# The second layer of a soft mixture of experts: its low half as a matmul of its own into the output's region, with the loads and the first stage rearranged

## The chip, the cores and the metric

The kernel runs on one core of a Trainium2 chip. The metric is the device time of one execution in microseconds (us), the median of several runs. A profile of one execution gives the durations used below.

## The reference

A small vision transformer block on 8 images of 64 tokens (512 tokens in all), 192 channels: a patch embedding, one attention layer, and a soft mixture of 32 experts with 32 slots each:

```python
h = _L0_tok_ref(x, L0_tok_W, L0_tok_b)                   # einsum over 768 inputs, + b
h = h + _L0_attn_ref(_layernorm(h, axis=-1), ...)        # softmax(q k) v, one head of 192
h = h + _L0_ffn_ref(_layernorm(h, axis=-1), ...)

# _L0_ffn_ref: E, S, H = 32, 32, 768
logits = jnp.einsum('bld,des->bles', xn, phin)
d_w = jax.nn.softmax(logits, axis=-1)
c_w = jax.nn.softmax(logits.reshape(b, l, E * S), axis=-1)
slots = jnp.einsum('bld,bles->besd', xn, d_w)
h = jax.nn.gelu(jnp.einsum('besd,edh->besh', slots, w1) + b1[:, None, :], approximate=False)
eo = jnp.einsum('besh,ehd->besd', h, w2) + b2[:, None, :]
return jnp.einsum('bkd,blk->bld', eo.reshape(b, E * S, d), c_w)
```

## The kernel before

Each engine has its own program, and semaphores order them. There are two stages.

**The head** (up to about 51 us) loads the inputs, computes the tokens, the attention and the logits of the experts. In it each engine's steps stand in an order written out by hand: `turns` sorts the pairs (time, step) of all step lists by their times and issues them in that order; an engine that waits in one step holds all later ones. t counts four tiles of 128 tokens. `tok` (PE, six products per tile) needs the tokens of tile t and the token weights; `stats1` (DVE) adds the bias `rb` and takes the layer norm's statistics; `phi_squares` (ACT) needs `phi`; `phi_sums` (DVE) and `phi_pow` (POOL) follow it. `w1_first` and `w2_first` on POOL split the first experts' weights. At the end come the maxima of the experts' logits (`far_max`, `less_far_max`, `token_max` on DVE; `far_exps`, `expert_max` on ACT) and the first group's slots (`slots_first` on PE, `slots_hi_first` on ACT, `slots_lo_first` on DVE), of which an expert's OWN quarter can be taken ahead of the REST.

The loads of the head are issued by SP in this order: attention weights (`wat`, `watC`), token weights (`wtk`), tokens 0, bias (`rb`, the same 192 numbers to each of 128 partitions), tokens 1, `phi`, scale (`scl`), tokens 2 and 3, then four experts' weights. Before the first load lands PE runs WARM_UP = 10 matmuls on a tile of ones (L808), each recorded as two instructions, as every fp32 matmul here is.

**The experts** go in 8 groups of 4, each group as two pairs (u = 0, 1). Both layers run in fp32r, with each operand x split as hi (x rounded to fp32r) + lo (x - hi), so that three products hi*hi, hi*lo, lo*hi stand for one. ACT makes the hi parts of w1 and w2 (`w1_split` L389, `w2_split` L394), DVE the lo parts (L565, L570). `f1_pair` (PE) is the first layer for both experts of a pair, 256 columns an instruction: products `w1h` with `xABh`, `w1h` with `xABl`, `w1l` with `xABh` for each of six tiles (L982), and the same for the remaining 64 channels (L998), where two instructions run beside each other. Its second half waits for the outputs of the pair before. ACT takes the gelu (`hf`, L407), DVE and ACT split it as `hh` and `hl` (L580, L583, L414).

`f2(e, u, second, r)` (PE) is the second layer for one expert and one half r of its 256 rows: for each of six tiles t of the hidden size

```python
mm(bank[:, 0:2 * D], hh[:, par, t, rows], w2s[:, par, t, :], start=(t == 0), stop=False)
x = mm(bank[:, 0:D], hl[:, par, t, rows], w2s[:, par, t, 0:D], start=False, stop=(t == HT - 1))
```

`w2s` holds hi and lo of w2 side by side, so the first (L1041) has 384 columns and leaves hh*w2h in columns 0 to 191 and hh*w2l in 192 to 383 of the bank; the second (L1042) has 192 columns and adds hl*w2h to the first half. The second operand of `mm`, here `hh` or `hl`, is the one that is loaded into the array (LDWEIGHTS, engine PEld). To end it, ACT copies columns 192 to 383 to `eol` (`low_copy`, L520), DVE adds `eol` to columns 0 to 191 into `eot` (`add_low`, L763) and SP sends `eot` to `eog` by DMA (L262), from which `combine` (PE, L1057) takes the weighted sum over slots, once a group. `eo_add` counts the additions and frees banks, `eol` and `eot`. `slots(j + 1)` (PE, L940) makes the next group's slots between the second layers of the second pair; ACT and DVE split them (`slots_hi` L420, `slots_lo` L599), and the next `f1_pair` waits for `sl_lo`.

At the end PE does the last group's outputs, `combine(NG - 2)`, `output_bias` (L1085: four fp32 matmuls of the experts' weights `gateT`, 32 rows, with b2), and `combine(NG - 1)`; DVE finishes and SP stores.

Of the kernel before, what the change touches and what calls it, by code (L numbers as in the profile page):

```python
# [11 lines left out]
F32 = mybir.dt.float32  # L12
# [5 lines left out]
P = 128  # L18
# [13 lines left out]
WARM_UP = 10  # L32
# [11 lines left out]
ALL, OWN, REST = slice(0, EG * S), slice(0, S), slice(S, EG * S)  # L44
FIRST_SLOTS = (((1, ALL), (0, OWN), (2, OWN), (3, OWN)), ((0, REST), (2, REST), (3, REST)))
# [3 lines left out]
def vit_block(nc, xT, wtokT, tokbias, wattnA, wattnC, phi, scale, b2, wts, out):  # L49
# [3 lines left out]
    with ctx:  # L53
# [3 lines left out]
        def sem(name):  # L57
# [14 lines left out]
        eol = sb("eol", [P, 2, D])  # L72
# [6 lines left out]
        gateT = sb("gateT", [E, NT * P])  # L79
# [9 lines left out]
        rb = sb("rb", [P, D])  # L89
# [4 lines left out]
        phT = sb("phT", [P, PT, D])  # L94
        scl = sb("scl", [P, 1])
        b2s = sb("b2s", [E, D])
# [23 lines left out]
        wtk = eog[:, 0:PK, :]  # L120
# [19 lines left out]
        wtok_in, bias_in, attn_in, phi_in, scl_in, b2_in = (  # L140
            sem(n) for n in ("wtok_in", "bias_in", "attn_in", "phi_in", "scl_in", "b2_in"))
# [24 lines left out]
        f2_bank, eo_cp, eo_add = (sem(n) for n in ("f2_bank", "eo_cp", "eo_add"))  # L166
# [67 lines left out]
        def _(sp):  # L234
# [3 lines left out]
            sp.dma_start(wat[:, :], wattnA).then_inc(attn_in, 16)  # L238
            sp.dma_start(watC[:, :], wattnC).then_inc(attn_in, 16)
            sp.dma_start(wtk, wtokT).then_inc(wtok_in, 16)  # L240
            tokens_in(0)
            sp.dma_start(rb[:, :], tokbias.partition_broadcast(P)).then_inc(bias_in, 16)
            tokens_in(1)
            sp.dma_start(phT[:, :, :], phi).then_inc(phi_in, 16)
            sp.dma_start(scl[:, :], scale.partition_broadcast(P)).then_inc(scl_in, 16)
            tokens_in(2)
            tokens_in(3)
# [4 lines left out]
            def body(j, first, last):  # L252
                for i in range(EG):
                    e = j * EG + i
                    for r in range(2):


                        sp.wait_ge(eo_add, e * 2 + (r + 1))
                        if i == 0 and r == 0 and not last:
                            wait(sp, comb, j)  # L260
                        at = S * i + SB * r
                        sp.dma_start((eog_last if last else eog)[at:at + SB, :, :], eot[:, 2 * (i % 2) + r, :]).then_inc(eo_in[i], 16)  # L262
# [15 lines left out]
        def _(pool):  # L278
# [10 lines left out]
            def phi_pow(_):  # L289
# [3 lines left out]
                pool.wait_ge(scl_in, 16)  # L293
# [43 lines left out]
            pool.wait_ge(tE_up, NT)  # L337
# [17 lines left out]
        def _(act):  # L355
# [66 lines left out]
            def slots_hi_first(part):  # L422

                for k, (q, n) in enumerate(FIRST_SLOTS[part]):
                    x = (xABh, xCh)[q // 2]
                    act.wait_ge(sl_mm, q + 1)
                    if part:
                        act.wait_ge(sl_lo, k + 2)
# [64 lines left out]
            def expert_max(t):  # L493
                act.wait_ge(nM_up, t + 1)
                nc.scalar.activation(tE[:, t, :], mE[:, t, :], ACT.Exp, bias=nM[:, t:t + 1]).then_inc(tE_up, 1)

            def gelu_table(_):
# [8 lines left out]
                  (expert_max, (44.9, 53.0, 53.3, 55.9,)), (slots_hi_first, (51.2, 54.5,)), (gelu_table, (57.4,)),  # L506
                  (lambda e: w1_split(e, e, e, 0), (18.3, 33.6,)), (lambda e: w2_split(e, e, e, 0), (36.7, 41.0,)))

            def body(j, first, last):
                for u in range(2):  # L510
# [4 lines left out]
                    def low_copy(second, r):  # L515
# [3 lines left out]
                        wait(act, eo_add, e * 2 + (r - 1))  # L519
                        nc.scalar.activation(eol[:, r, :], f2_bank_of(u, second, r)[:, D:2 * D],  # L520
# [6 lines left out]
                    low_copy(0, 0)  # L527
                    if more:
                        w1_split(a + 3, 1, nxt + 1, grp)
                    low_copy(0, 1)  # L530
                    if u == 1 and not last:
                        slots_hi(j + 1)
                    if last and u == 0:
                        act.wait_ge(gT_mm, 1)
                        nc.scalar.activation(gateT[:, :], R[0:E, 4, :], ACT.Copy).then_inc(gT_up, 1)
# [7 lines left out]
                    low_copy(1, 0)  # L543
                    low_copy(1, 1)
# [6 lines left out]
        def _(dve):  # L551
# [58 lines left out]
            def stats1(t):  # L610

                if t == 0:
                    dve.wait_ge(bias_in, 16)
# [118 lines left out]
            def totals():  # L732

                dve.wait_ge(tE_up, NT)
                link(nc.vector.tensor_tensor(uE[:, :, :], sE[:, :, :], tE[:, :, :], ALU.mult))
                link(nc.vector.tensor_reduce(uS[:, :], uE[:, :, :], AX.X, ALU.add))
# [8 lines left out]
                  (less_far_max, (42.2, 48.4, 51.4, 54.9,)), (token_max, (43.7, 51.1, 51.2, 54.7,)),  # L745
# [3 lines left out]
            def body(j, first, last):  # L749
                for u in range(2):  # L750
# [24 lines left out]
                    add_low(0, 0)  # L775
                    if more:
                        w1_split(a + 3, 1, nxt + 1, grp)
                    add_low(0, 1)
# [23 lines left out]
        def _(pe):  # L802
# [20 lines left out]
            def fold_vo(_):  # L823
# [332 lines left out]
```

## Time and profile before

| | us |
|---|---|
| median of 3 runs | 319.04 (318.97 to 320.19) |
| the profiled execution | 318.56 |
| its span in the profile | 316.7 |
| PE busy in the span | 302.6 |
| DVE / ACT / POOL busy | 250.0 / 227.0 / 61.2 |

The profiled execution's time is 1.9 us more than its span: what lies ahead of the first and behind the last recorded instruction. The engines are PE (TensorE matmul), PEld (its weight load, beside PE), DVE (VectorE), ACT (ScalarE), POOL (GpSimd) and SP (SyncE, whose queue issues the DMAs). A PE row's duration runs to a modelled end that overlaps the next instruction, so the distance between two starts tells what an instruction costs in a row of many.

### The profile page before, as it was taken

How to read it: one execution, taken by the hardware profiler on the slowest of the kernel's cores; microseconds unless marked ns; L12 is line 12 of the kernel's file. 1: busy time of each engine (PE TensorE's matmuls, PEld its weight loads, DVE VectorE, ACT ScalarE, POOL GpSimd, SP SyncE). 2: the span in 40 equal slices, each digit the busy share in tenths (PEclk: the TensorE clock that was granted, in tenths of full speed). 3: DMA queues.
4: the chain of work that ended last, by engine and by line, in shares of the span. 5: the costliest groups of instructions: out<-in, count | busy, mean ns of one | idle time of the engine just before them, and what ended most of it. 6: DMA issues, size and time to landing. Idle time of an engine off the chain costs nothing.

```text
span 316.7 us, 7617 instructions
## 1 busy us (share of the span) xinstructions
PE 302.6 (96%) x2606; PEld 281.6 (89%) x2606; DVE 250.0 (79%) x432; ACT 227.0 (72%) x496; POOL 61.2 (19%) x107
## 2 busy tenths in 40 slices
PE   8998989899999999999999999999999999999995
PEld 8888657799899988998999899999999999999994
DVE  0446888798977997699788978897879787979751
ACT  1387957969686968678767877787779686958830
POOL 1171870106000600060005000510042003300000
PEclk9999999999999999999999999999999999999998
DMA  7892000038554648382829191919191919182111
GB/s 207 358 413 87 1 2 0 2 94 257 175 177 150 201 107 245 87 263 61 290 52 297 36 312 36 313 27 317 29 310 31 279 66 296 52 272 77 42 37 62
DMA packets 20432, 48.45 MB, mean 153 GB/s; under 512 B 2397, under 2 KB 11261, under 8 KB 20414
## 3 DMA queue, kind: packets, MB, share of 16 engines
q1 hardware_dynamic: 20414, 48.21, 48.0%
q8 instruction: 11, 0.18, 0.3%
q14 instruction: 7, 0.06, 0.1%
HBM read 41.51 MB, written 0.39 MB: 132 GB/s over the span
## 4 chain that ended last, share of the span: by engine, by line
PE 51%; DVE 13%; ACT 13%; issue 12%; DMA 5%; POOL 4%; SPq 1%; DVEq 0%; ACTq 0%
PE R L982 15%; PE R L1041 14%; PE R L998 7%; ACT hf L407 7%; PE R L1042 6%; PE Y L1057 4%; DMA pe_exp<-xT_dram 3%; DVE xCl L599 3%; POOL w1l L318 2%; DVE xABl L599 2%; DVE hl L583 2%; DVE w1l L565 2%; DMA eog<-eot 2%; ACT hh L414 2%; DVE eot L763 1%
## 5 line engine op out<-in xcount | busy, mean ns | idle before, releaser
L1041 PE MATMUL R<-w2s,hh 128*128 128x384 f32 x384 | 113.9, 364 | 1.5 <-DVE eot L763 0.9
L1042 PE MATMUL R<-w2s,hl 128*128 128x192 f32 x384 | 96.2, 251 | 0.0
L407 ACT ACTIVATE hf<-R,raw 128x256 f32<-128x256 f32 x192 | 74.0, 504 | 28.5 <-PE R L998 28.5
L1041 PEld LDWEIGHTS R<-w2s,hh 128*128 128x128 f32 x384 | 72.1, 188 | 5.1 <-issue 4.4
L1042 PEld LDWEIGHTS R<-w2s,hl 128*128 128x128 f32 x384 | 73.3, 191 | 0.0
L583 DVE TENSOR_TENSOR hl<-hf,hh 128x512 fp32r<-128x512 f32 x96 | 67.1, 726 | 2.1
L982 PE MATMUL R<-xABh,w1h 128*128 128x256 f32 x192 | 56.8, 296 | 1.9 <-DVE xCl L599 1.6
L982 PE MATMUL R<-xABl,w1h 128*128 128x256 f32 x192 | 54.2, 282 | 0.0
L982 PE MATMUL R<-xABh,w1l 128*128 128x256 f32 x192 | 54.1, 282 | 0.0
L308 POOL TENSOR_TENSOR dwn<-pe_exp,rE 128x128 f32 (+1 forms) x32 | 18.2, 593 | 180.9 <-DVE rE L702 177.7
L570 DVE TENSOR_TENSOR w2s<-raw,w2s 128x1152 fp32r<-128x1152 f32 x30 | 40.6, 1353 | 9.9 <-ACT w2s L394 9.9
L580 DVE CAST hh<-hf 128x512 fp32r<-128x512 f32 x64 | 31.6, 493 | 16.7 <-ACT hf L407 16.7
L520 ACT ACTIVATE eol<-R 128x192 f32<-128x192 f32 x64 | 22.7, 357 | 28.5 <-PE R L1042 27.7
L565 DVE TENSOR_TENSOR w1l<-raw,w1h 128x1152 fp32r<-128x1152 f32 x30 | 40.5, 1349 | 1.7 <-ACT w1h L389 1.7
L982 PEld LDWEIGHTS R<-xABh,w1h 128*128 128x128 f32 x192 | 36.4, 190 | 5.8 <-DVE xCl L599 2.2
L389 ACT ACTIVATE w1h<-raw 128x1152 fp32r<-128x1152 f32 x32 | 39.3, 1227 | 0.0
L394 ACT ACTIVATE w2s<-raw 128x1152 fp32r<-128x1152 f32 x32 | 37.4, 1170 | 0.0
L982 PEld LDWEIGHTS R<-xABh,w1l 128*128 128x128 f32 x192 | 36.6, 190 | 0.0
L982 PEld LDWEIGHTS R<-xABl,w1h 128*128 128x128 f32 x192 | 36.5, 190 | 0.0
L998 PE MATMUL R<-xCh,w1h 64*128 64x256 f32 x192 | 28.9, 297 | 1.5 <-issue 1.5
L998 PE MATMUL R<-xCl,w1h 64*128 64x256 f32 x192 | 27.2, 279 | 0.0
L998 PE MATMUL R<-xCh,w1l 64*128 64x256 f32 x192 | 27.1, 278 | 0.0
(180 smaller groups left out, 433.5 us busy)
## 6 DMA issues: line engine op xcount, KB each, us to landing
raw<-wts_dram SPq DMA_DIRECT2D x32, 579.0 KB, 5.9
raw<-wts_dram SPq DMA_DIRECT2D x32, 576.0 KB, 4.1
eog<-eot SPq DMA_DIRECT2D x56, 96.0 KB, 3.0
pe_exp<-xT_dram SPq DMA_DIRECT2D x4, 384.0 KB, 9.1
phT<-phi_dram SPq DMA_DIRECT2D x1, 768.0 KB, 9.8
phT<-eot SPq DMA_DIRECT2D x8, 96.0 KB, 2.8
eog<-wtokT_dram SPq DMA_DIRECT2D x1, 576.0 KB, 5.1
wat<-wattnA_dram SPq DMA_DIRECT2D x1, 385.5 KB
```

The source lines that it names most:

```text
L389: nc.scalar.activation(w1h[:, par, :], raw[:, slot, 0:W1], ACT.Copy).then_inc(w1_hi, 1)
L394: nc.scalar.activation(w2s[:, par, :, 0:D], raw[:, slot, W1:W1 + W2].rearrange("p (t d) -> p t d", t=HT), ACT.Copy).then_inc(w2_hi, 1)
L407: g = nc.scalar.activation(hf[:, at:at + ROWS], f1_bank_of(slot // 2, par, k)[:, m * ROWS:(m + 1) * ROWS], ACT.Gelu, bias=raw[:, slot, W1 ...
L520: nc.scalar.activation(eol[:, r, :], f2_bank_of(u, second, r)[:, D:2 * D], ACT.Copy).then_inc(eo_cp, 1)
L565: nc.vector.tensor_tensor(w1l[:, par, :], raw[:, slot, 0:W1], w1h[:, par, :].bitcast(F32), ALU.subtract).then_inc(w1_lo, 1)
L570: nc.vector.tensor_tensor(w2s[:, par, :, D:2 * D], raw[:, slot, W1:W1 + W2].rearrange("p (t d) -> p t d", t=HT), w2s[:, par, :, 0:D].bitca ...
L580: nc.vector.tensor_copy(hh[:, par, 2 * k:2 * k + 2, :], hidden(par, k)).then_inc(h_hi, 1)
L583: nc.vector.tensor_tensor(hl[:, par, 2 * k:2 * k + 2, :], hidden(par, k), hh[:, par, 2 * k:2 * k + 2, :].bitcast(F32), ALU.subtract).then_ ...
L982: y = mm(tile_of(second, t), w[:, second, c], x[:, slot, :], start=(not second and p == 0 and t % 2 == 0), stop=(second == 1 and p == 2), ...
L998: y = mm(tile_of(second, t), w[rows, second, c], x[rows, slot, :], start=(second == 1 and p == 0 and t in BANK_FIRST), stop=(second == 0 a ...
L1041: mm(bank[:, 0:2 * D], hh[:, par, t, rows], w2s[:, par, t, :], start=(t == 0), stop=False)
L1042: x = mm(bank[:, 0:D], hl[:, par, t, rows], w2s[:, par, t, 0:D], start=False, stop=(t == HT - 1))
```

## The change

- **Second layer.** Each tile t now takes three matmuls of 192 columns, hh*w2h, hh*w2l, hl*w2h, all into columns 0 to 191 of the bank. ACT alone copies the sum to `eot` (`outputs`, in the places of `low_copy`), and waits itself for the earlier DMA from the same quarter of `eot`. `eol`, `add_low` and `eo_add` are gone; all that waited for `eo_add` waits for `eo_cp`. `sums_of` on DVE goes ahead of the last `w2_split`.
- **Loads.** The attention weights come in two parts, keys and queries first (`attn_in`), values and outputs behind (`vo_in`). The bias is a seventh row block of the token weights' load, the scale a last column of `phi`'s, and `phi` comes behind tokens 2 instead of behind tokens 1. WARM_UP is 4.
- **End of the head.** `token_max` and `expert_max` run once for all four tiles; the first slots take OWN of all four quarters first, then the REST of quarters 2, 3, 0, 1; `f1_pair` of the first pair waits in three steps.
- **Output bias.** b2 and the weights are split in hi and lo and stacked in 96 rows, so that `output_bias` is one fp32r matmul per tile; DVE makes the parts in `totals`.

The diff, cut to its core:

```diff
-WARM_UP = 10
+WARM_UP = 4
...
-ALL, OWN, REST = slice(0, EG * S), slice(0, S), slice(S, EG * S)
-FIRST_SLOTS = (((1, ALL), (0, OWN), (2, OWN), (3, OWN)), ((0, REST), (2, REST), (3, REST)))
+OWN, REST = slice(0, S), slice(S, EG * S)
+FIRST_SLOTS = (((0, OWN), (1, OWN), (2, OWN), (3, OWN)), ((2, REST), (3, REST), (0, REST), (1, REST)))
...
-        eol = sb("eol", [P, 2, D])
...
-        gateT = sb("gateT", [E, NT * P])
+        gateT = sb("gateT", [3 * E, NT * P], F32R)
...
+        b2s = sb("b2s", [3 * E, D])
+        b2r = sb("b2r", [3 * E, D], F32R)
+        uR = sb("uR", [P, NT, 3 * E], F32R)
...
-        wtk = eog[:, 0:PK, :]
+        wtk, rb = eog[:, 0:PK, :], eog[:, PK, :]
+        phT = phi_in_rows[:, 0:PT * D].rearrange("p (c d) -> p c d", c=PT)
+        scl = phi_in_rows[:, PT * D:]
...
-            sp.dma_start(wat[:, :], wattnA).then_inc(attn_in, 16)
-            sp.dma_start(watC[:, :], wattnC).then_inc(attn_in, 16)
-            sp.dma_start(wtk, wtokT).then_inc(wtok_in, 16)
+            for part, done in ((slice(0, VC), attn_in), (slice(VC, None), vo_in)):
+                sp.dma_start(wat[:, part], wattnA[:, part]).then_inc(done, 16)
+                sp.dma_start(watC[:, part], wattnC[:, part]).then_inc(done, 16)
+            sp.dma_start(eog[:, 0:PK + 1, :], wtokT).then_inc(wtok_in, 16)
             tokens_in(0)
-            sp.dma_start(rb[:, :], tokbias.partition_broadcast(P)).then_inc(bias_in, 16)
             tokens_in(1)
-            sp.dma_start(phT[:, :, :], phi).then_inc(phi_in, 16)
-            sp.dma_start(scl[:, :], scale.partition_broadcast(P)).then_inc(scl_in, 16)
             tokens_in(2)
+            sp.dma_start(phi_in_rows[:, :], phi).then_inc(phi_in, 16)
             tokens_in(3)
...
-                        sp.wait_ge(eo_add, e * 2 + (r + 1))
+                        sp.wait_ge(eo_cp, e * 2 + (r + 1))
...
-                pool.wait_ge(scl_in, 16)
+                pool.wait_ge(phi_in, 16)
...
-            pool.wait_ge(tE_up, NT)
+            pool.wait_ge(tE_up, 1)
...
-                        act.wait_ge(sl_lo, k + 2)
+                        act.wait_ge(sl_lo, min(k + 3, 4))
...
-            def expert_max(t):
-                act.wait_ge(nM_up, t + 1)
-                nc.scalar.activation(tE[:, t, :], mE[:, t, :], ACT.Exp, bias=nM[:, t:t + 1]).then_inc(tE_up, 1)
+            def expert_max(_):
+                act.wait_ge(nM_up, 1)
+                nc.scalar.activation(tE[:, :, :], tE[:, :, :], ACT.Exp).then_inc(tE_up, 1)
...
-                  (expert_max, (44.9, 53.0, 53.3, 55.9,)), (slots_hi_first, (51.2, 54.5,)), (gelu_table, (57.4,)),
+                  (expert_max, (56.3,)), (slots_hi_first, (51.2, 53.4,)), (gelu_table, (57.4,)),
...
-                    def low_copy(second, r):
+                    def outputs(second, r):
 
                         e = a + second
                         act.wait_ge(f2_bank, e * 2 + (r + 1))
-                        wait(act, eo_add, e * 2 + (r - 1))
-                        nc.scalar.activation(eol[:, r, :], f2_bank_of(u, second, r)[:, D:2 * D],
+                        if u == 1:
+                            act.wait_ge(eo_in[second], j * EO_IN + EO_IN)
+                        elif not first:
+                            act.wait_ge(eo_in[2 + second], j * EO_IN)
+                        nc.scalar.activation(eot[:, 2 * second + r, :], f2_bank_of(u, second, r)[:, 0:D],
                                              ACT.Copy).then_inc(eo_cp, 1)
...
-                    low_copy(0, 0)
+                    outputs(0, 0)
...
-                    dve.wait_ge(bias_in, 16)
+                    dve.wait_ge(wtok_in, 16)
...
-            def token_max(t):
-
-                dve.wait_ge(far_mx, t + 1)
-                dve.wait_ge(lgm_up, t + 1)
-                nc.vector.tensor_reduce(nM[:, t:t + 1], mE[:, t, :], AX.X, ALU.max, negate=True).then_inc(nM_up, 1)
+            def token_max(_):
+
+                dve.wait_ge(far_mx, NT)
+                dve.wait_ge(lgm_up, NT)
+                link(nc.vector.tensor_reduce(nM[:, :], mE[:, :, :], AX.X, ALU.max))
+                nc.vector.tensor_tensor(tE[:, :, :], mE[:, :, :], nM[:, :].unsqueeze(2).broadcast_to([P, NT, E]),
+                                        ALU.subtract).then_inc(nM_up, 1)
...
-                dve.wait_ge(tE_up, NT)
+                dve.wait_ge(tE_up, 1)
+                dve.wait_ge(b2_in, 16)
+                link(nc.vector.tensor_copy(b2r[:, :], b2s[:, :]))
+                nc.vector.tensor_tensor(b2r[2 * E:, :], b2s[2 * E:, :], b2r[2 * E:, :].bitcast(F32), ALU.subtract)
                 link(nc.vector.tensor_tensor(uE[:, :, :], sE[:, :, :], tE[:, :, :], ALU.mult))
+                link(nc.vector.tensor_copy(uR[:, :, 0:E], uE[:, :, :]))
+                nc.vector.tensor_tensor(uR[:, :, E:2 * E], uE[:, :, :], uR[:, :, 0:E].bitcast(F32), ALU.subtract)
+                nc.vector.tensor_copy(uR[:, :, 2 * E:], uE[:, :, :]).then_inc(gate_up, 1)
...
-                  (less_far_max, (42.2, 48.4, 51.4, 54.9,)), (token_max, (43.7, 51.1, 51.2, 54.7,)),
+                  (less_far_max, (42.2, 48.4, 50.0, 54.9,)), (token_max, (55.2,)),
...
-                    def add_low(second, r):
-
-                        e = a + second
-                        dve.wait_ge(eo_cp, e * 2 + (r + 1))
-                        if u == 1:
-                            dve.wait_ge(eo_in[second], j * EO_IN + EO_IN)
-                        elif not first:
-                            dve.wait_ge(eo_in[2 + second], j * EO_IN)
-                        nc.vector.tensor_tensor(eot[:, 2 * second + r, :], f2_bank_of(u, second, r)[:, 0:D], eol[:, r, :],
-                                                ALU.add).then_inc(eo_add, 1)
...
-                    add_low(1, 0)
-                    add_low(1, 1)
+                    if u == 0 and not last:
+                        sums_of(j + 1)
                     if more:
                         w2_split(a + 3, 1, nxt + 1, grp)
-                    if u == 0 and not last:
-                        sums_of(j + 1)
...
+                pe.wait_ge(vo_in, 32)
...
-                wait(pe, eo_add, a * 2)
+                wait(pe, eo_cp, a * 2)
+                if first:
+                    pe.wait_ge(sl_lo, 4 + 2)
+                    pe.wait_ge(far_cp, 2 * NT)
+                half_rows(1)
                 if first:
                     pe.wait_ge(sl_lo, 4 + MORE)
-                    pe.wait_ge(far_cp, 2 * NT)
-                half_rows(1)
                 full_rows(1)
...
-                    pe.wait_ge(eo_add, e * 2 - (1 if u == 0 or r == 0 else 0))
+                    pe.wait_ge(eo_cp, e * 2 - (1 if u == 0 or r == 0 else 0))
                 for t in range(HT):
                     if r == 0 and t % 2 == 0:
                         pe.wait_ge(h_lo, e * 3 + (t // 2 + 1))
                     rows = slice(P * r, P * r + P)
-                    mm(bank[:, 0:2 * D], hh[:, par, t, rows], w2s[:, par, t, :], start=(t == 0), stop=False)
+                    mm(bank[:, 0:D], hh[:, par, t, rows], w2s[:, par, t, 0:D], start=(t == 0), stop=False)
+                    mm(bank[:, 0:D], hh[:, par, t, rows], w2s[:, par, t, D:2 * D], start=False, stop=False)
                     x = mm(bank[:, 0:D], hl[:, par, t, rows], w2s[:, par, t, 0:D], start=False, stop=(t == HT - 1))
...
-                    x = nc.tensor.transpose(R[0:E, 4, P * t:P * t + P], uE[:, t, :], ident[:, :])
+                    x = nc.tensor.transpose(R[0:3 * E, 4, P * t:P * t + P], uR[:, t, :].bitcast(F32), ident[:, :])
...
-                    mm(Y[:, t // 2, D * (t % 2):D * (t % 2) + D], gateT[:, P * t:P * t + P], b2s[:, :],
+                    mm(Y[:, t // 2, D * (t % 2):D * (t % 2) + D], gateT[:, P * t:P * t + P], b2r[:, :],
...
-        "wtokT": wtok,
-        "tokbias": t("L0_tok_b"),
+        "wtokT": np.concatenate([wtok, bias], axis=1),
         "wattnA": attn[:P],
         "wattnC": attn[P:],
-        "phi": t("L0_ffn_phi").reshape(D, PT, P).transpose(2, 1, 0),
-        "scale": t("L0_ffn_scale"),
-        "b2": t("L0_ffn_b2"),
+        "phi": np.concatenate([phi, scale], axis=1),
+        "b2": np.concatenate([t("L0_ffn_b2")] * 3),
```

## Rows read from the trace of the kernel before

**Rows 1.** The page: busy time, share of the span, instructions of each engine.
```profile
PE 302.6 (96%) x2606; PEld 281.6 (89%) x2606; DVE 250.0 (79%) x432; ACT 227.0 (72%) x496; POOL 61.2 (19%) x107
```
**Rows 2.** Windows: length, busy us of PE, PEld, DVE, ACT, POOL, granted clock, DMA.
```profile
4.00:6.00 2.00, 2.00 (x10) 1.85 (x9) 0.00 (x0) 0.00 (x0) 0.00 (x0) 1.00 1.01 304
...
181.80:214.10 32.30, 31.92 (x292) 30.23 (x292) 27.92 (x43) 24.56 (x50) 5.35 (x8) 1.00 0.56 170
```
**Rows 3.** Timeline of PE, first layer into second: start, duration, engine, line, operation.
```profile
204.34 0.28 PE L982 MATMUL R<-xABh,w1l 128*128 128x256 f32 x1
204.46 0.34 PE L1041 MATMUL R<-w2s,hh 128*128 128x384 f32 x1
204.64 0.25 PE L1042 MATMUL R<-w2s,hl 128*128 128x192 f32 x1
204.73 0.36 PE L1041 MATMUL R<-w2s,hh 128*128 128x384 f32 x1
204.92 0.25 PE L1042 MATMUL R<-w2s,hl 128*128 128x192 f32 x1
205.01 0.36 PE L1041 MATMUL R<-w2s,hh 128*128 128x384 f32 x1
```
**Rows 4.** Timeline of PEld in the second layer.
```profile
158.58 0.19 PEld L1041 LDWEIGHTS R<-w2s,hh 128*128 128x128 f32 x1
158.69 0.19 PEld L1042 LDWEIGHTS R<-w2s,hl 128*128 128x128 f32 x1
158.86 0.19 PEld L1041 LDWEIGHTS R<-w2s,hh 128*128 128x128 f32 x1
```
**Rows 5.** Groups of instructions by form: count, busy us, mean ns, idle before.
```profile
L982 PEld LDWEIGHTS R<-xABl,w1h 128*128 128x128 f32 x192 | 36.5, 190 | 0.0
L763 DVE TENSOR_TENSOR eot<-R,eol 128x192 f32<-128x192 f32 x64 | 21.7, 350 | 6.4 <-ACT eol L520 6.4
L520 ACT ACTIVATE eol<-R 128x192 f32<-128x192 f32 x64 | 22.7, 357 | 28.5 <-PE R L1042 27.7
```
**Rows 6.** Timeline of PE at the end of a group.
```profile
210.27 0.44 PE L1041 MATMUL R<-w2s,hh 128*128 128x384 f32 x1 [0.20 <-DVE eot L763]
...
213.67 0.25 PE L1042 MATMUL R<-w2s,hl 128*128 128x192 f32 x1
214.12 0.38 PE L982 MATMUL R<-xABh,w1h 128*128 128x256 f32 x1 [0.19 <-DVE xCl L599]
```
**Rows 7.** Waits of PE, 84 to 280 us: total us, times, longest.
```profile
PE R L982 <- DVE xCl L599: 1.6, 7, 0.3
PE R L1041 <- DVE eot L763: 0.9, 5, 0.2
```
**Rows 8.** Timeline of the head.
```profile
1.14 4.63 PE L808 MATMUL R<-ones 128*128 128x128 f32 x20 [1.14 <-POOL mhalf L281]
...
5.63 1.01 PE L812 MATMUL Y<-wat 128*128 128x193 f32 x2
...
7.81 0.49 PE L812 MATMUL R<-wat 128*128 128x192 f32 x2
...
13.43 0.36 ACT L360 ACTIVATE hf<-phT 128x192 f32<-128x192 f32 x1 [3.57 <-DMA phT<-phi_dram]
```
**Rows 9.** Timeline of the head, two later stretches.
```profile
14.47 2.22 PE L832 MATMUL R<-eog,pe_exp 128*128 128x192 f32 x12 [0.33 <-DMA pe_exp<-xT_dram]
...
18.48 1.65 POOL L291 TENSOR_TENSOR pinv<-pss,mhalf 128x8 f32<-128x8 f32 x1
```
**Rows 10.** Timeline of ACT at the head's end.
```profile
54.84 0.33 ACT L495 ACTIVATE tE<-mE,nM 128x32 f32<-128x32 f32 x1
```
**Rows 11.** Timeline of the last microseconds.
```profile
308.02 0.36 DVE L763 TENSOR_TENSOR eot<-R,eol 128x192 f32<-128x192 f32 x1 [1.35 <-ACT eol L520]
309.00 1.56 PE L1085 MATMUL Y<-b2s,gateT 32*128 32x192 f32 x8
310.50 2.97 PE L1057 MATMUL Y<-phT,xT 96*64 96x192 f32 x32
```

More of the change, by code:

```diff
@@ L43, with vit_block @@
 BANK_FIRST = (0, 2, 4)
-ALL, OWN, REST = slice(0, EG * S), slice(0, S), slice(S, EG * S)
-FIRST_SLOTS = (((1, ALL), (0, OWN), (2, OWN), (3, OWN)), ((0, REST), (2, REST), (3, REST)))
+OWN, REST = slice(0, S), slice(S, EG * S)
+FIRST_SLOTS = (((0, OWN), (1, OWN), (2, OWN), (3, OWN)), ((2, REST), (3, REST), (0, REST), (1, REST)))
 MORE = len(FIRST_SLOTS[1])
-def vit_block(nc, xT, wtokT, tokbias, wattnA, wattnC, phi, scale, b2, wts, out):
+def vit_block(nc, xT, wtokT, wattnA, wattnC, phi, b2, wts, out):
     out_v = out.rearrange("b l d -> (b l) d").rearrange("(t p) d -> p t d", p=P)
@@ L88, in vit_block @@
         v = sb("v", [P, NT, D])
-        rb = sb("rb", [P, D])
         wat = sb("wat", [P, 3 * D1 + D])
@@ L93, in vit_block @@
         gvo = sb("gvo", [P, 2, D])
-        phT = sb("phT", [P, PT, D])
-        scl = sb("scl", [P, 1])
-        b2s = sb("b2s", [E, D])
+        phi_in_rows = sb("phi_in_rows", [P, PT * D + 1])
+        b2s = sb("b2s", [3 * E, D])
+        b2r = sb("b2r", [3 * E, D], F32R)
+        uR = sb("uR", [P, NT, 3 * E], F32R)
         st = sb("st", [P, NT, 6])
@@ L136, in vit_block @@
         SLOT_BANKS = (0, 1, 2, 5)
-        wtok_in, bias_in, attn_in, phi_in, scl_in, b2_in = (
-            sem(n) for n in ("wtok_in", "bias_in", "attn_in", "phi_in", "scl_in", "b2_in"))
+        wtok_in, attn_in, vo_in, phi_in, b2_in = (
+            sem(n) for n in ("wtok_in", "attn_in", "vo_in", "phi_in", "b2_in"))
         tok_in = [sem(f"tok_in{t}") for t in range(NT)]
@@ L165, in vit_block @@
         f1_bank, gelu_bank, h_hi, h_hi1, h_lo = (sem(n) for n in ("f1_bank", "gelu_bank", "h_hi", "h_hi1", "h_lo"))
-        f2_bank, eo_cp, eo_add = (sem(n) for n in ("f2_bank", "eo_cp", "eo_add"))
+        f2_bank, eo_cp = (sem(n) for n in ("f2_bank", "eo_cp"))
         cws_up, cwT_mm, cwT_up, comb = (sem(n) for n in ("cws_up", "cwT_mm", "cwT_up", "comb"))
@@ L526, in body @@
                         w1_split(a + 2, 0, nxt, grp)
-                    low_copy(0, 0)
+                    outputs(0, 0)
                     if more:
                         w1_split(a + 3, 1, nxt + 1, grp)
-                    low_copy(0, 1)
+                    outputs(0, 1)
                     if u == 1 and not last:
@@ L534, in body @@
                         act.wait_ge(gT_mm, 1)
-                        nc.scalar.activation(gateT[:, :], R[0:E, 4, :], ACT.Copy).then_inc(gT_up, 1)
+                        nc.scalar.activation(gateT[:, :], R[0:3 * E, 4, :], ACT.Copy).then_inc(gT_up, 1)
                     if u == 0:
@@ L542, in body @@
                         w2_split(a + 2, 0, nxt, grp)
-                    low_copy(1, 0)
-                    low_copy(1, 1)
+                    outputs(1, 0)
+                    outputs(1, 1)
                     if more:
@@ L774, in body @@
                         w1_split(a + 2, 0, nxt, grp)
-                    add_low(0, 0)
                     if more:
                         w1_split(a + 3, 1, nxt + 1, grp)
-                    add_low(0, 1)
                     if u == 1 and not last:
@@ L794, in _ @@
                     dve.wait_ge(half_comb, 1)
-                    dve.wait_ge(gate_up, 1)
+                    dve.wait_ge(gate_up, 2)
                 elif t == 2:
@@ L1108, in _ @@
             combine(NG - 1, True)
-_INS = ["xT", "wtokT", "tokbias", "wattnA", "wattnC", "phi", "scale", "b2", "wts"]
+_INS = ["xT", "wtokT", "wattnA", "wattnC", "phi", "b2", "wts"]
 def kernel(**inputs):
@@ L1124 @@
     wtok = t("L0_tok_W").T.reshape(PK, P, D).transpose(1, 0, 2)
+    bias = np.broadcast_to(t("L0_tok_b"), (P, 1, D))
+    phi = t("L0_ffn_phi").reshape(D, PT, P).transpose(2, 1, 0).reshape(P, PT * D)
+    scale = np.broadcast_to(t("L0_ffn_scale").reshape(1, 1), (P, 1))
     attn = np.zeros((D1, 3 * D1 + D), np.float32)
```

## The prediction, made before the changed kernel ran

> **What bounds the kernel now.** I read the page's busy times first. PE is busy 302.6 of 316.7 us, far ahead of DVE (250.0) and ACT (227.0) [rows 1]. A busy share alone proves little, since a PE row's end is modelled and reaches over the next row. So I took the windows next: a group of four experts takes 32.3 us and PE is busy in 31.9 of them [rows 2]. Then the timeline of PE: within a group the starts follow each other evenly, with hardly a gap, and that pattern repeats eight times. Between 51 and 308 us the price of one PE instruction, counted from start to start, is therefore what sets the time. The waits view shows the exceptions: PE waits for DVE at the end of a group, 7 times for the last slots (L599) and 5 times for an addition to `eot` (L763) [rows 7]. There DVE is level with PE. The head (to 51 us) is another matter: a chain over DMA, POOL, ACT, DVE, PE in turn; the tail is PE alone.
>
> **The second layer, the large term.** For each tile t PE now issues 384 + 192 columns and will issue 192 + 192 + 192: the same columns, one instruction more, and one LDWEIGHTS more. There are 32 experts x 2 halves x 6 tiles = 384 tiles t.
>
> What a tile costs today: L1041 starts at 204.73, the next at 205.01, later ones in steps of 0.284 to 0.286; I use 0.285 us. It splits unevenly. From L1041 (384 columns) to L1042 is 0.19 to 0.20 us, from L1042 (192 columns) to L1041 only 0.09 [rows 3]. Taken at face value a matmul of 192 columns costs 0.088, three cost 0.264 and the change gains 0.021 a tile. But another row contradicts that reading. The first L1041 of this stretch comes behind a matmul of 256 columns; it lasts 0.34 and the next start comes after 0.18. Every L1041 that comes behind a 192 column matmul lasts 0.36, with 0.195 to the next start [rows 3]. The same instruction is about 0.02 us longer when its predecessor was short. Its start is stamped early and it then stands still, waiting for something that 192 columns don't cover. The weight loads say what: the LDWEIGHTS of L1041 starts at 158.58, that of L1042 at 158.69, the next of L1041 at 158.86 [rows 4]. Two loads of 128 columns follow each other by 0.11 us and no less, though the second one has nothing else to wait for. So 192 columns cost 0.088 + 0.02 = 0.108 to 0.11 us in truth, because the load beside them takes that long, and 384 columns cost 0.285 - 0.11 = 0.175.
>
> In the new order each of the three matmuls has 192 columns and a load of 128 columns beside it. I take 0.110 us for each: 0.330 a tile, 0.045 more than now, x 384 = **+17.3 us**. Lower bound: the face value, 0.264 a tile, 384 x -0.021 = -8.1 us. Upper bound: the first layer's matmuls, 256 columns with the same load beside them, follow each other by 0.12 us [rows 3]; should three in a row cost that much here too, it is 0.360 a tile, 384 x 0.075 = +28.8 us. I stay near the load's distance because it is measured in this very loop. No load is saved by `hh` standing twice in a row: the first layer takes `w1h` for two products running, and the trace has 192 loads for the second of them [rows 5]. Nor do I expect a price for writing the same PSUM columns three times running, as the first layer does that.
>
> The Trainium skill ("TensorE: Matmul & The Clock Gate", section "LDWEIGHTS (loading the stationary operand)") says that a weight load takes its column count divided by 1.2 GHz; 128 columns are then 107 ns, and this would make a tile 0.321 and the term an estimated +13.8 us. The trace agrees to 3 ns in the distance of the loads.
>
> **What DVE gives up.** 64 additions of 350 ns, 21.7 us of DVE time [rows 5]. Most of it lies beside PE and is worth nothing. What is worth something is the end of a group. From L1042 at 213.67 to L982 at 214.12 is 0.45 us where 0.09 is normal: 0.36 us in which PE waits for `slots_lo`, behind which two additions stand in DVE's order (0.7 us with their cost). It happens 7 times: -2.5 us. In front of it, PE waits 0.20 us, some 0.35 with the hidden part of the modelled end, for the addition that frees a bank behind a 1.35 us weight split (L1041 at 210.27) [rows 6]; 5 times [rows 7]: -1.8 us. The copy on ACT takes the place of that on ACT, from the same bank with the same 192 columns (357 ns [rows 5]), so ACT gains no work and frees the bank sooner. Together **-4.3 us**, between 0 and -5. If PE becomes slower by 12 x 4 x 0.045 = 2.2 us a group, DVE and ACT fall still further behind PE as bounds, and these waits can't come back. The new wait of ACT, for the DMA that read the same part of `eot` half a group (16 us) ago, is over long before, as such a DMA lands in about 3 us; if it were not, gelu would stand behind it.
>
> **The head.** The bytes ahead of tokens 2 fall by those of `phi`, 768 KB. Now `phi` is seen at 13.43 [rows 8] and tokens 2 at 14.47 [rows 9], so 1.04 us lies between loads of 384 KB; tokens 2 should come at about 12.4 and `phi` at 14.5. That makes `phi_squares` a microsecond later and holds ACT's step behind it (x1T of tile 0); but `pinv` on POOL, which starts at 18.48 [rows 9] only after the third tile's power, loses that predecessor. I get -0.3 us there. At the head's end ACT loses the four small `tE` rows, the last 0.33 us long right ahead of the last `far_exps` (54.84) [rows 10], against one later row; DVE loses four `token_max` rows for two; the second half of the first `f1_pair` can begin before all REST parts are there. I take -0.7. WARM_UP: PE's first 20 rows take 4.63 us, 0.23 each, for 128 columns; the pair of L812 takes 1.01 us at 5.63 and 0.49 at 7.81 [rows 8]. The granted clock reads 1.00 in 4 to 6 us [rows 2], but the pace is that of the lower level (1.2 GHz) and gives way to the higher (2.4 GHz) only after the warm-up and the first folds. A warm row of 192 columns costs 0.165 to 0.18 (12 in 2.22 us [rows 9]), a cold one about as much again on top. With 8 rows the warm-up ends near 3 us. The first part of the attention weights is half the bytes and lands about 4 us, so PE pauses, and up to 28 rows (16 of the folds, 12 of tile 0) may run at the lower pace: at most 28 x 0.165 = 4.6 us of PE more, of which the wait for tokens hides the larger part. **Head: -1.0 us**, between -2.5 and +2.5.
>
> **The tail.** `output_bias` is 8 rows in 1.50 us (309.00 to 310.50) [rows 11] and becomes 4 matmuls of 192 columns, about 0.5 us: -1.0. The last output must be there in time: its addition (308.02, 0.36 long) goes, so the DMA starts 0.36 sooner. DVE has five more small operations in `totals`, under the cover of four additions that go there. **-1.0 us**, between -1.4 and 0.
>
> **Sum.** 318.6 + 17.3 - 4.3 - 1.0 - 1.0 = 329.6 us against the profiled execution; the median is 0.5 above that execution, which gives 330.1. I forecast **330**.
>
> **Rivals.**
> *The weight load hides after all* (it ends faster). A 192 column matmul costs its face value 0.088: 318.6 - 8.1 - 4.3 - 2.0 = 304, and about 305 as a median. For it speaks the plain distance of the starts; against it the two durations of L1041 [rows 3] and the even 0.11 of the loads [rows 4]. It decides at a definite point: the other terms bring 6.3 us, or 16 ns a tile, so the change breaks even at 0.301 a tile, 100 ns a matmul. The Trainium skill's rule for isolated matmuls (same page, section "Back-to-back issue gap"), columns divided by 2.4 GHz and 2.5 ns, is on this side: 82.5 ns, an estimate near 298.
> *Every matmul costs 0.12*, as in the first layer: +28.8 instead of +17.3, 341.6 as a median. For it: the same form of load, the same data type, and a 256 column matmul there pays 13 ns above its columns at 2.4 GHz. Against it: the 192 column one pays no 0.12 now.
> *Matmul term as forecast, but DVE's relief buys nothing* (PE waits move to ACT, whose copies now free both bank and `eot`, behind its weight splits of 1.2 us): 334.4. In the rows PE waits for DVE's L599 and L763, not for ACT.
> *The cold start costs*: tile 0 late by 2 to 3 us on top, 333.
>
> **How the numbers follow.** Chances: forecast and its close neighbours (105 to 114 ns a matmul) 0.58; 0.12 each 0.14; relief lost or cold start 0.16; hidden load 0.09; something else that ends near no change 0.03. A change of 0.5% (1.6 us) is about what a measurement can tell. Slower by more than that holds all but the last two: 0.88; same 0.03; faster 0.09. The range leaves out the hidden load and part of the 0.12 case: low end 105 ns a matmul (+11.5) with the best head, 323; high end 339.
>
> **What the profile would show.** In the second layer, starts of 0.11 apart, 0.33 a tile, PEld rows likewise, and 1152 rows in place of 768; if they read 0.088, the first rival holds. A group of 32.3 + 2.2 - 0.6 = 33.9 us. No wait of PE for L599 from the second group on. DVE busy about 20 us less, ACT alike. `phi` later than tokens 2. L1085 with 4 rows. The prediction would be wrong if three matmuls into one region interlocked, or if a load could start before the matmul ahead of it does.

## The result, and the profile after

The changed kernel takes 329.9 us (median of 4, 328.9 to 331.1) against 319.0 before: a ratio of 1.034, 95% interval 1.029 to 1.039. The forecast was 330. The profiled execution spans 327.1 us, 10.4 more than before.

The page of the changed kernel, busy times:

```profile
PE 317.5 (97%) x2974; PEld 299.4 (92%) x2974; DVE 230.2 (70%) x372; ACT 226.7 (69%) x494; POOL 52.1 (16%) x107
```

Beside [rows 1], VectorE is 20 us less busy, ScalarE as much as before, and PE has 368 rows more: 384 in the second layer, 4 fewer in the output bias (L1085), 12 fewer in the warm-up. The windows, one group of experts (columns as in [rows 2]):

```profile
186.20:220.15 33.95, 33.95 (x342) 32.67 (x342) 25.21 (x34) 24.59 (x49) 4.02 (x8) 1.00 0.50 163
```

A group takes 33.95 us in place of 32.3, and PE is busy in all of it. Where each group loses is in the timeline of PE, at the same place as [rows 3]:

```profile
175.72 0.28 PE L979 MATMUL R<-xABh,w1l 128*128 128x256 f32 x1
175.84 0.25 PE L1040 MATMUL R<-w2s,hh 128*128 128x192 f32 x1
175.93 0.28 PE L1041 MATMUL R<-w2s,hh 128*128 128x192 f32 x1
176.05 0.27 PE L1042 MATMUL R<-w2s,hl 128*128 128x192 f32 x1
176.16 0.27 PE L1040 MATMUL R<-w2s,hh 128*128 128x192 f32 x1
176.27 0.27 PE L1041 MATMUL R<-w2s,hh 128*128 128x192 f32 x1
```

The starts of the second layer lie 0.11 to 0.12 us apart, and ten tiles (176.16 to 179.51) take 3.35 us: 0.335 a tile and 0.112 a matmul, in place of 0.285 a tile. One start is different, and it is the one to look at: the first L1040 comes behind a matmul of 256 columns, lasts 0.25 and is followed after 0.09. It is the only one here whose weights were loaded beside 256 columns. The timeline of PEld shows how the loads of the others follow each other:

```profile
177.97 0.19 PEld L1042 LDWEIGHTS R<-w2s,hl 128*128 128x128 f32 x1
178.08 0.19 PEld L1040 LDWEIGHTS R<-w2s,hh 128*128 128x128 f32 x1
178.19 0.19 PEld L1041 LDWEIGHTS R<-w2s,hh 128*128 128x128 f32 x1
```

Load after load at 0.11 us, where [rows 4] had 0.11 and 0.17 in turn. At a group's end the gap of [rows 6] has closed: from the last L1042 to the first layer is 0.11 us, not 0.45.

```profile
185.91 0.27 PE L1042 MATMUL R<-w2s,hl 128*128 128x192 f32 x1
186.02 0.30 PE L979 MATMUL R<-xABh,w1h 128*128 128x256 f32 x1
```

The waits view has no entry for PE between 84 and 290 us; both lines of [rows 7] are gone. The head:

```profile
3.62 1.01 PE L808 MATMUL Y<-wat 128*128 128x193 f32 x2 [0.40 <-DMA watC<-wattnC_dram]
...
8.27 0.84 PE L811 MATMUL R<-watC 65*65 65x192 f32 x2
...
12.48 0.36 ACT L360 ACTIVATE hf<-phi_in_rows 128x192 f32<-128x192 f32 x1 [2.78 <-DMA phi_in_rows<-phi_dram]
```

The folds begin 2 us earlier than in [rows 8], but the pair at 8.27 still lasts 0.84, the lower pace, where before the pair at 7.81 lasted 0.49. They end where they ended before. `phi` is there at 12.48, a microsecond earlier. At the end of the head, inside the first `f1_pair`, a wait of PE has become shorter. Before:

```profile
56.52 0.39 PE L998 MATMUL R<-xCh,w1h 64*128 64x256 f32 x2 [1.50 <-issue]
```

and after:

```profile
54.54 0.39 PE L995 MATMUL R<-xCh,w1h 64*128 64x256 f32 x2 [0.28 <-issue]
```

The number in brackets is PE's idle time ahead of the row. The first half of this `f1_pair` takes 5.19 us from its first matmul to that of the second half, in place of 6.42. The tail:

```profile
318.69 0.33 ACT L523 ACTIVATE eot<-R 128x192 f32<-128x192 f32 x1 [1.68 <-PE R L1042]
320.04 0.69 PE L1085 MATMUL Y<-b2r,gateT 96*128 96x192 f32 x4
320.66 3.15 PE L1057 MATMUL Y<-phi_in_rows,xT 96*64 96x192 f32 x32
322.29 1.17 PEld L1057 LDWEIGHTS Y<-phi_in_rows,xT 32*64 32x64 f32 x16 [0.46 <-DMA phi_in_rows<-eot]
```

The output bias takes 0.62 us, 0.88 less than in [rows 11]. But behind it PE now waits for the DMA of the last output.

### The profile page after: what moved, and what is told of

Same layout as the page of the kernel before. It is cut to its first block, busy times and chain, and to the rows that moved or that the text cites. A ratio compares the mean times of both kernels' runs of the same rounds, so it can differ in the third digit from the quotient of the medians.

```text
span 327.1 us, 8228 instructions
## 1 busy us (share of the span) xinstructions
PE 317.5 (97%) x2974; PEld 299.4 (92%) x2974; DVE 230.2 (70%) x372; ACT 226.7 (69%) x494; POOL 52.1 (16%) x107
## 4 chain that ended last, share of the span: by engine, by line
PE 83%; DVE 5%; POOL 4%; ACT 4%; DMA 2%; issue 1%; SPq 0%; DVEq 0%; ACTq 0%; POOLq 0%
PE R L979 21%; PE R L1040 14%; PE R L1042 13%; PE R L1041 13%; PE R L995 11%; PE R L937 4%; PE Y L1057 3%; POOL w1l L318 2%; PE R L829 1%; PE R L1077 1%; DVE pe_exp L681 1%; POOL w2s L326 1%; DMA phi_in_rows<-eot 1%; DMA watC<-wattnC_dram 1%; ACT hf L407 1%
## 5 line engine op out<-in xcount | busy, mean ns | idle before, releaser
L1040 PE MATMUL R<-w2s,hh 128*128 128x192 f32 x384 | 106.8, 278 | 0.3 <-DVE hl L586 0.3
L1041 PE MATMUL R<-w2s,hh 128*128 128x192 f32 x384 | 105.3, 274 | 0.0
L1042 PE MATMUL R<-w2s,hl 128*128 128x192 f32 x384 | 105.3, 274 | 0.0
L1040 PEld LDWEIGHTS R<-w2s,hh 128*128 128x128 f32 x384 | 73.6, 192 | 3.0 <-issue 1.7
L1042 PEld LDWEIGHTS R<-w2s,hl 128*128 128x128 f32 x384 | 73.7, 192 | 0.0
L1041 PEld LDWEIGHTS R<-w2s,hh 128*128 128x128 f32 x384 | 73.7, 192 | 0.0
L586 DVE TENSOR_TENSOR hl<-hf,hh 128x512 fp32r<-128x512 f32 x96 | 63.5, 690 | 2.8
L573 DVE TENSOR_TENSOR w2s<-raw,w2s 128x1152 fp32r<-128x1152 f32 x30 | 41.6, 1386 | 33.0 <-ACT w2s L394 32.2
L979 PE MATMUL R<-xABl,w1h 128*128 128x256 f32 x192 | 54.2, 282 | 0.0
L523 ACT ACTIVATE eot<-R 128x192 f32<-128x192 f32 x64 | 22.1, 347 | 39.3 <-PE R L1042 39.2
L308 POOL TENSOR_TENSOR dwn<-pe_exp,rE 128x128 f32 (+1 forms) x32 | 13.1, 437 | 194.4 <-DVE rE L707 191.2
L583 DVE CAST hh<-hf 128x512 fp32r<-128x512 f32 x64 | 28.2, 440 | 21.8 <-ACT hf L407 21.8
L568 DVE TENSOR_TENSOR w1l<-raw,w1h 128x1152 fp32r<-128x1152 f32 x30 | 39.8, 1353 | 4.7 <-ACT w1h L389 4.7
```

Source lines behind the costliest of these rows:

```text
L568: nc.vector.tensor_tensor(w1l[:, par, :], raw[:, slot, 0:W1], w1h[:, par, :].bitcast(F32), ALU.subtract).then_inc(w1_lo, 1)
L573: nc.vector.tensor_tensor(w2s[:, par, :, D:2 * D], raw[:, slot, W1:W1 + W2].rearrange("p (t d) -> p t d", t=HT), w2s[:, par, :, 0:D].bitca ...
L583: nc.vector.tensor_copy(hh[:, par, 2 * k:2 * k + 2, :], hidden(par, k)).then_inc(h_hi, 1)
L586: nc.vector.tensor_tensor(hl[:, par, 2 * k:2 * k + 2, :], hidden(par, k), hh[:, par, 2 * k:2 * k + 2, :].bitcast(F32), ALU.subtract).then_ ...
L979: y = mm(tile_of(second, t), w[:, second, c], x[:, slot, :], start=(not second and p == 0 and t % 2 == 0), stop=(second == 1 and p == 2), ...
L1040: mm(bank[:, 0:D], hh[:, par, t, rows], w2s[:, par, t, 0:D], start=(t == 0), stop=False)
```

## The experiments

Eleven kernels ran. Times are medians. The ratio is to runs of the kernel before on the same chip.

**1. The second layer's change alone.** The kernel before, with all parts of the diff that belong to the second layer:

```diff
-mm(bank[:, 0:2 * D], hh[:, par, t, rows], w2s[:, par, t, :], start=(t == 0), stop=False)
+mm(bank[:, 0:D], hh[:, par, t, rows], w2s[:, par, t, 0:D], start=(t == 0), stop=False)
+mm(bank[:, 0:D], hh[:, par, t, rows], w2s[:, par, t, D:2 * D], start=False, stop=False)
...
-add_low(0, 0)
+# outputs(second, r) on ScalarE as in the changed kernel, eo_cp for eo_add
```

> The kernel before with the second layer's change alone: three matmuls of 192 columns, ScalarE alone copies, nothing changed in the head, the loads and the output bias. If the forecast's terms add up, this is slower than the changed kernel by what head and tail gave there (f1 of group 0 starts 0.75 us earlier after the change, the end of the head and the tail some 1.5 more): a tile at 0.334 us, 331 to 333 us. If head and tail gave nothing, 330.

331.7 us, ratio 1.042 (1.036 to 1.048). The whole loss is in the second layer. That loads, head and output bias took part of it back fits the ratios (1.042 against 1.034), but their intervals overlap.

**2. Three matmuls, two regions.** The kernel before, with its copy and its addition; only the 384 columns are parted.

```diff
-mm(bank[:, 0:2 * D], hh[:, par, t, rows], w2s[:, par, t, :], start=(t == 0), stop=False)
+mm(bank[:, 0:D], hh[:, par, t, rows], w2s[:, par, t, 0:D], start=(t == 0), stop=False)
+mm(bank[:, D:2 * D], hh[:, par, t, rows], w2s[:, par, t, D:2 * D], start=False, stop=False)
```

> The kernel before, only the 384 column matmul parted in two of 192: hh*w2h into columns 0 to 191, hh*w2l into columns 192 to 383, so no columns are written three times running, and the copy and the addition stay. Theory (a weight load of 128 columns takes 0.11 us and a matmul can't be shorter): a tile at 0.334 us as after the change, waits for VectorE gone by the slack that PE leaves, 331 to 334 us. Rival (three matmuls into one region hold each other up): a tile at 0.285 or less and 319 us or less.

331.3 us, ratio 1.042 (1.036 to 1.048), the same as the first run. Timeline of PE in this run:

```profile
176.91 0.27 PE L1041 MATMUL R<-w2s,hh 128*128 128x192 f32 x1
177.02 0.27 PE L1042 MATMUL R<-w2s,hh 128*128 128x192 f32 x1
177.13 0.28 PE L1043 MATMUL R<-w2s,hl 128*128 128x192 f32 x1
177.25 0.27 PE L1041 MATMUL R<-w2s,hh 128*128 128x192 f32 x1
```

Again 0.11 apart. Writing one region three times costs nothing; parting the 384 columns is the whole price. This run still makes 64 additions on VectorE, and yet PE waits for nothing between 84 and 290 us. So a slower PE is enough to remove the waits. Run 8 below shows that the lost additions are enough as well: there PE keeps the old pace and waits for nothing in the same stretch either. In the changed kernel both hold at once.

**3 to 5. What is it that takes 0.11 us?** The changed kernel with 64 loaded columns (half of the rows are left out), with 96 moving columns (half of the channels are left out), and with both:

```diff
-rows = slice(P * r, P * r + P)
+rows = slice(P * r, P * r + 64)            # runs 3 and 5, into bank[0:64, ...]
-mm(bank[:, 0:D], hh[:, par, t, rows], w2s[:, par, t, 0:D], start=(t == 0), stop=False)
+mm(bank[:, 0:96], hh[:, par, t, rows], w2s[:, par, t, 0:96], start=(t == 0), stop=False)   # runs 4 and 5
```

> The changed kernel with each loaded operand of the second layer cut from 128 to 64 columns (half of the 256 rows per expert are left out); the same number of instructions, 192 moving columns each, one region. Theory of the load: the load takes half as long, the 192 columns now set the distance, 80 ns plus the 8 to 13 ns that other matmuls pay, 0.088 to 0.093 us each, 0.264 to 0.279 a tile, 303 to 309 us. Rivals (price of an instruction, or of one region): no change, 0.334 a tile and 330 us.

> The changed kernel with 96 moving columns in each second-layer matmul in place of 192 (half of the outputs' channels are left out); loads of 128 columns stay. Theory of the load: nothing changes, 0.334 us a tile, 329 to 330 us, though PE has half the columns to multiply. Rival (the columns set the price, with an overhead of 31 ns for each matmul): 0.040 less for each matmul, 0.12 a tile, 46 us less, until VectorE binds at some 27 us a group: about 280 us.

> The changed kernel with loads of 64 columns and 96 moving columns in the second layer (rows and channels left out). If the load is the floor and PE keeps its higher clock: 0.055 to 0.065 us a matmul, 0.18 a tile, PE 26.6 us a group, VectorE about level with it, 275 to 285 us. If the clock falls as it did with 96 moving columns and full loads, where a matmul went from 0.111 to 0.213 us: stretches at 0.11 a matmul, 285 to 310 us.

304.1 us, 371.4 us and 297.1 us. The starts, first with 64 loaded and 192 moving columns:

```profile
183.46 0.26 PE L1041 MATMUL R<-w2s,hh 128*64 128x192 f32 x1
183.55 0.25 PE L1042 MATMUL R<-w2s,hh 128*64 128x192 f32 x1
183.64 0.25 PE L1043 MATMUL R<-w2s,hl 128*64 128x192 f32 x1
```

then with 128 loaded and 96 moving columns, in two stretches of one execution:

```profile
184.56 0.27 PE L1040 MATMUL R<-w2s,hh 128*128 128x96 f32 x1
184.67 0.27 PE L1041 MATMUL R<-w2s,hh 128*128 128x96 f32 x1
184.78 0.37 PE L1042 MATMUL R<-w2s,hl 128*128 128x96 f32 x1
184.96 0.41 PE L1040 MATMUL R<-w2s,hh 128*128 128x96 f32 x1
185.17 0.41 PE L1041 MATMUL R<-w2s,hh 128*128 128x96 f32 x1
```

and with 64 and 96:

```profile
151.36 0.22 PE L1041 MATMUL R<-w2s,hh 128*64 128x96 f32 x1
151.42 0.22 PE L1042 MATMUL R<-w2s,hh 128*64 128x96 f32 x1
151.48 0.22 PE L1043 MATMUL R<-w2s,hl 128*64 128x96 f32 x1
```

| distance of starts, us | 192 moving columns | 96 moving columns |
|---|---|---|
| 128 loaded columns | 0.112 | 0.112 (at the higher clock) |
| 64 loaded columns | 0.089 | 0.058 |

With 128 loaded columns it makes no difference whether 192 or 96 columns follow: the load sets the distance. With 64 loaded columns 192 moving ones cost 0.089, 0.080 for the columns at 2.4 GHz and 0.009 on top. By the same working 96 moving columns would take 0.049 (an estimate); they cost 0.058, half of what 128 loaded columns cost, so there the load is again the longer part. The time is the longer of the two, not their sum, and 0.112 is no price of an instruction by itself, since instructions come at 0.058 too. That settles the cause. The Trainium skill ("TensorE: Matmul & The Clock Gate", section "LDWEIGHTS (loading the stationary operand)") gives columns divided by 1.2 GHz: 107 and 53 ns. The measured distances, where the load is the bound, are 5 ns above.

Run 5 missed the 275 to 285 us that I had expected for a load as the floor at the higher clock: PE waits 14.0 us there for VectorE, in seven waits for the slots, and its mean granted clock was 0.97.

The run with 96 moving columns was 42 us slower than the changed kernel (its four executions took 362 to 378 us), not equal to it as I had expected, and that is another matter. In the windows of PE (length, busy, granted clock, DMA share and GB/s):

```profile
68.00:76.00 8.00, 8.00 (x39) 0.50 0.54 173
84.00:92.00 8.00, 8.00 (x87) 1.00 0.28 74
108.00:116.00 8.00, 8.00 (x39) 0.50 0.53 173
```

In stretches the granted clock is 0.50, the level of 1.2 GHz, and each matmul then takes 0.21 us (184.96 to 185.17). Just before the pace fell, from 184.22 to 184.78 in the execution above, PE had not paused: the starts were 0.11 apart, with 96 columns behind each load.

**6. The rest of the change alone.** The changed kernel with `f2`, `low_copy`, `add_low` and the order of `sums_of` as before.

> The changed kernel with the second layer put back (384 + 192 columns, copy of the low half on ScalarE, addition on VectorE); loads, end of the head and output bias stay as changed. It shows what these three gave. From the spans (first f1 0.75 us earlier, tail 0.64 shorter) and from the 1.8 us by which the layer's change alone was slower than the whole change: 1.5 to 2 us faster than before, 317 to 317.5 us. The forecast had 2.0. If the gain of head and tail only showed where PE is the bound: no change, 319.

318.2 us, ratio 0.998 (0.995 to 1.000). The gain is at most half a per cent: 0.75 us by the ratio, 0.3 us by the two medians on this chip, and hardly clear of none. It is not the 2 us of the forecast. Between 84 and 290 us the waits are those of before:

```profile
PE R L992 <- DVE xCl L600: 1.6, 7, 0.3
PE R L1053 <- DVE eot L772: 1.0, 5, 0.2
```

Behind that, in the last group, stands a wait that the kernel before does not have:

```profile
291.93 0.44 PE L1053 MATMUL R<-w2s,hh 128*128 128x384 f32 x1 [0.81 <-DVE eot L772]
```

VectorE's steps in `totals` take 1.99 us here (288.29 to 290.28) in place of 0.73, as they also make the hi and lo parts for the output bias, and the addition that PE waits for stands behind them. From its first matmul to its last of the second layer the last group takes 29.6 us here and 28.6 before. The run with WARM_UP = 10 has the same wait. The changed kernel, without additions, has none, so this run understates what the three changes gave there.

**7. The same with WARM_UP = 10.**

> The run of the rest alone, with WARM_UP back at 10. If the cold pace of the folds and of tile 0 costs in the changed kernel, this is faster by up to 1 us: 316. If the head's chain goes over VectorE, POOL and the loads anyway, the same within 0.3 us, 317.

318.5 us, ratio 0.998 (0.996 to 1.001). In its profile the folds begin at 5.57 instead of 3.69 and end sooner (8.6 instead of 9.3 us), as their starts are 0.33 us apart and not 0.64. The first `f1_pair` began at 50.46, against 52.12 in the profile of run 6. But this start differs as much between kernels with one and the same head: it lies between 50.6 and 52.7 us in seven profiles with the changed head (54.2 in run 4, whose clock fell at times), and between 50.4 and 52.3 in four with the old one. One profile of each is no measure of the head, and the medians tell no difference.

**8. No addition.** The changed kernel with 384 + 192 columns, hh*w2l left out of the outputs:

```diff
-mm(bank[:, 0:D], hh[:, par, t, rows], w2s[:, par, t, 0:D], start=(t == 0), stop=False)
-mm(bank[:, 0:D], hh[:, par, t, rows], w2s[:, par, t, D:2 * D], start=False, stop=False)
+mm(bank[:, 0:2 * D], hh[:, par, t, rows], w2s[:, par, t, :], start=(t == 0), stop=False)
```

> The changed kernel with 384 + 192 columns a tile, but without the addition: the low half hh*w2l stays in columns 192 to 383 and is left out of the output. VectorE is free of 64 additions and PE is at the old pace. If VectorE's relief is worth what the forecast said (4.3 us), 313 us; by the groups of the changed trace (PE saves 0.8 us a group beside its matmuls) 311 to 312. If the relief is worth nothing by itself, 317 us as with the additions.

311.8 us, ratio 0.979 (0.975 to 0.984). At the old pace of PE the additions do cost something: 6.4 us against run 6. It is about what this change could have won, had three matmuls cost what two did; some 0.8 us of it is the wait in run 6's last group.

**9. Another order on VectorE.** Run 6, with

```diff
+add_low(0, 0)
 if more:
     w1_split(a + 2, 0, nxt, grp)
-add_low(0, 0)
-if more:
-    w1_split(a + 3, 1, nxt + 1, grp)
 add_low(0, 1)
 if u == 1 and not last:
     slots_lo(j + 1)
+if more:
+    w1_split(a + 3, 1, nxt + 1, grp)
```

> The run of the rest alone, with VectorE's order changed in each pair: the first addition ahead of the weight split that it stood behind, and the split of slots (slots_lo) ahead of the second weight split. If PE's waits at the end of a group are for what stands ahead of these two in VectorE's order, they go: 2.5 us for L599 and 1.8 for L763, 313 us. Rival: the weight split that is now later makes the second half of f1_pair wait and gives it back, 316 to 318 us.

311.7 us, ratio 0.978 (0.974 to 0.982): the fastest kernel here that leaves nothing out, and as fast as run 8, with all additions in place. The end of a group and its window:

```profile
208.98 0.25 PE L1054 MATMUL R<-w2s,hl 128*128 128x192 f32 x1
209.07 0.30 PE L992 MATMUL R<-xABh,w1h 128*128 128x256 f32 x1
```
```profile
179.90:211.50 31.60, 31.60 (x294) 30.21 (x296) 27.90 (x43) 24.59 (x49) 5.36 (x8) 1.00 0.53 174
```

0.09 us from the last matmul to the first layer, 31.6 us a group, PE never idle. The addition was not dear, it stood in the wrong place. Which of the two moved steps, the addition or `slots_lo`, brings how much was not run apart.

**10. That order in the kernel before, nothing else.**

> The kernel before with VectorE's order alone changed: the first addition ahead of the weight split, slots_lo ahead of the second weight split. If the order brings all of what the run of the rest with this order gained, 312 to 313 us; if that gain needed the changed loads and the changed output bias as well, 315 or more.

312.9 us, ratio 0.979 (0.975 to 0.983). The order alone brings the gain.

**11. That order in the changed kernel.**

> The changed kernel with slots_lo ahead of the second weight split on VectorE. Theory: with three matmuls a tile PE waits for nothing at a group's end, so the order is worth nothing, 330 us, 33.96 us a group. Rival: VectorE still sets part of the time there, 327 or less.

330.7 us, ratio 1.035 (1.031 to 1.039), 33.96 us a group. As forecast, no effect: PE waits for nothing there.

## Why the prediction was right

The median came out at 329.9 for 330. The main step, the load as the price of a matmul, is shown. Its size came out 1.6 us too small and the relief at the waits 2.1 us too small, and these two cancel; that the sum meets the median to 0.1 us is luck. The terms as the runs show them: 18.9 for the matmuls, -6.4 for the waits, -1.2 at the end of the head and -0.6 in the tail make 10.7 us, where 10.9 were measured.

- **The bound.** PE's price from start to start sets the time between 51 and 308 us, beside the waits below: right. The group's length follows from it in every run: 31.6 us for PE alone with two matmuls a tile (runs 8 and 9), 33.95 with three; the difference of 2.35 over 48 tiles is 0.049 a tile.
- **The matmul term.** Forecast 0.045 a tile and +17.3 us; measured 0.049 to 0.050, 384 times: +18.9 to +19. The mechanism is shown by runs 2 to 5, the size was off by 2 ns a matmul: I took the distance of the loads as 0.110, and it is 0.112. The early start stamp, read from two durations of one and the same instruction, told the true price of 192 columns that the plain distance of 0.088 hid. The first rival (hidden load) is refuted, as is the rival of 0.12 each.
- **The waits at a group's end.** Forecast -4.3 us, for 7 x 0.36 and 5 x 0.35. This term was mis-sized. A group of before takes 32.3 us, PE alone needs 31.6: 0.7, about 5 us over seven. In the spans, groups 1 to 6 grew by 9.2 us (194.6 to 203.8) while their matmuls grew by 14.2; the 5.0 between are six times this 0.7 and one wait of 0.65 for a DMA ahead of `combine`, which I had not counted. Over the whole kernel it is more: run 1 lost 12.5 us where its matmuls add 18.9, so the waits were worth about 6.4. The forecast put them down to VectorE's lost additions and named PE's slack only as what keeps them away. Run 2 shows that the slack alone removes them, with all additions in place, and run 8 that the lost additions alone do so too.
- **The head.** Forecast -1.0: -0.3 from the order of the loads, -0.7 at the head's end. The step on the loads failed. `phi` was to come at 14.5 us; it came at 12.48, and its first use lies between 12.3 and 13.4 us in four profiles with the old order of loads and between 12.5 and 13.8 in nine with the new one. So the order did not move its arrival by the microsecond that I worked out from two rows 1.04 us apart; what sets it is not shown. The first `f1_pair` began 0.75 us earlier, but that start differs by 2 us between profiles of the same head. The head's end gave more than forecast: 1.2 us, as the first half of the first `f1_pair` takes 5.2 us in place of 6.4, in every profile with the changed head against every one with the old. Which of the changes there did it was not run apart. The cold pace came as described and cost nothing that the medians can tell (run 7).
- **The tail.** Forecast -1.0; from the end of the second layer to the end of the span it is 0.64 less (9.15 and 8.51 us). Of the 0.88 that the output bias gave, PE waits part away for the last output's DMA, which I had taken to be in time.
- Head and tail together were to give 2.0 us. By the medians the changed kernel is 1.8 us faster than run 1, which lacks them (the intervals overlap), and the 1.2 and 0.64 above make as much. Run 6 gave less, as its last group has the new wait of 0.8 us.

What stays open: how the gain of the head's end divides among its changes, and what sets the scatter of 2 us in the start of the first `f1_pair`, which is as large as any gain sought there.

## What to carry to other kernels

In these runs a matmul in a row of many cost the longer of its columns and its weight load: before one wide matmul is parted into several, put the load's time (128 columns of fp32r, 0.11 us here) beside the columns' time of each part. When the timeline stamps one form of instruction with two durations, look at what stood ahead of it, as the longer one hides a wait. And where the bound engine waits a few tenths of a microsecond for another one's small operation, first look at what stands ahead of that operation in its queue: moving two steps gave 2%, the same as leaving the additions out.

## What the hardware showed that I had not expected

A PE that never pauses can lose its clock. With 128 loaded and 96 moving columns a matmul, the granted clock was 0.50 over whole stretches of 8 us with PE busy in all of them, and the mean over the span 0.86 in the profiled execution; the median was 371 us instead of 330, though half of the multiplications of its second layer were gone. With 64 loaded and 96 moving columns the mean was 0.97, though there PE also waits 14 us for VectorE; with 192 moving columns it was 0.996 to 1.00 in the profiles. At the level of 0.50 the distance of the starts was 0.213 us, against 0.112 at the higher level, so the loads that set it become slower with the clock too. Why the clock fell, no run here shows.
